# Four expert chunks instead of three, with three routings, own row buffers per chunk and a quartered combine

## The chip, the cores and the metric

The kernel runs on one core of one Trainium2 chip. The metric is the device time of one execution in microseconds (us), the median of several runs. The times of this kernel agree within about 0.3%.

## The reference

16 sequences of 512 tokens with 128 features, so 8192 tokens or 64 tiles of 128 tokens. Two attention layers and two mixture-of-experts layers follow each other, each added to its input. The layers in question are the two expert layers:

```python
logits = x_flat @ gate_w.T                      # 8 experts
probs = jax.nn.softmax(logits / TEMPERATURE, axis=-1)
topk_probs, topk_idx = jax.lax.top_k(probs, TOPK)        # TOPK = 2
hidden = jax.nn.relu(jnp.einsum('th,ehf->tef', x_flat, w1) + b1[None])   # 128 -> 512
all_out = jnp.einsum('tef,efh->teh', hidden, w2) + b2[None]              # 512 -> 128
...
y_flat = jnp.sum(gathered * topk_probs[:, :, None], axis=1)
...
x = x + attn_a(layernorm(x)); x = x + ffn(layernorm(x))
x = x + attn_b(layernorm(x)); x = x + ffn(layernorm(x))
```

All of it is float32.

## The kernel before

`hybrid` (L1505) runs five stages one behind the other, with a barrier between them: `load_phase` (L113), attention A, expert layer 1 (`ffn_phase`, L909), attention B, expert layer 2. The residual x stays in SBUF (`x_sb`), 64 tiles of 128 x 128.

**An expert layer** computes for each token only its two experts. It copies each normalized row twice into a DRAM buffer in which the rows are sorted by expert, runs the experts over tiles of 128 sorted rows ("slots"), stores the results in a second DRAM buffer, and gathers each token's two result rows back. It does this in chunks, `CHUNK_TILES = (20, 32, 12)` tiles of tokens. Since each expert's rows are rounded up to whole tiles, a chunk of n tiles takes 2n + 7 slots (`SLOT_TILES`): 47, 71 and 31, 149 in all.

- **Routing.** VectorE (DVE) normalizes all 64 tiles (L1488), TensorE (PE) transposes them in 16 batches of four tiles (L1196) and multiplies them with the gate (L1205), ScalarE (ACT) copies the transposes. `front(f)` (L1333) is a chain of small DVE operations, each waiting for the one before: softmax, two top choices, counts through two PE products (`count_rows`, L1210), positions `slot_of` (L1413). `front(0)` routes chunk 0, `front(1)` chunks 1 and 2. `find_experts` (L1416) then writes which expert each slot belongs to (`expert_of`).
- **Scatter and gather.** GpSimd (POOL) issues indirect DMAs of one tile of rows each: `scatter(c)` two for each tile of tokens (L1150), `gather(c)` likewise (L1168), in the order scatter 0, scatter 1, gather 0, scatter 2, gather 1, gather 2. Chunks 0 and 2 share their DRAM buffers (`dram[c % 2]`), so chunk 2's loads and scatter wait for gather 0.
- **Slots.** `slot_steps` (L1030) gives each engine the same software pipeline: eight written-out steps, a hardware loop over four steps (`Fori`, L1044), six written-out steps. In a step the queue of SyncE (SP) loads a slot's rows and stores another's result, PE transposes (L1231), multiplies up (L1239, eight matmuls' rows in the profile) and down (L1248, eight), ACT copies and applies relu (L1286, L1293), DVE copies the expert's first weight `f_w_now` (L1439) and adds the bias into `f_ys` (L1445). DVE writes exactly one `f_ys` for each slot. At the head of every group of four steps `begin` loads the expert numbers from `expert_of` into registers (`experts`, L1062; L1068 in the trace), on PE, ACT and twice on DVE. PE, ACT and DVE start the slots only when both routings and `find_experts` are through.
- **Between chunks** SP first stores the last result of a chunk and then issues the first loads of the next (L1105 to L1115), so the pipeline empties and fills again.
- **Combine.** `combine(c, part)` (L1449) multiplies the gathered rows with their gate values and adds them to x (L1459), and in layer 1 takes the statistics for the next normalization (L1472, L1474). Chunk 0's twelve parts are put between slot steps at the end of chunk 1 and the start of chunk 2; chunks 1 and 2 are combined after the last slot. In layer 2 SP stores a chunk of `out` when it is combined (L1120).
- **Zeros.** `load_phase` fills both "sorted" DRAM buffers with zeros through the SP queue (L133), 47 + 71 = 118 tiles of 64 KB. The first load of attention A, the table `rel_bias` (`aa_heads_raw`, L811), comes behind them on the same queue.

## Time and profile before

| | |
|---|---|
| time, median of 3 runs | 3073.25 us (3068.41 to 3075.96) |
| span of the profiled execution, first to last instruction | 3065.2 us |
| expert layer 1, from its first instruction on DVE to attention B's first | 1094.4 to 1584.1 us |
| expert layer 2, likewise to the end | 2577.5 to 3065.2 us |
| busy share: PE, DVE, ACT, POOL | 83%, 64%, 56%, 37% |

Only the span of the profiled execution is known, not a time of its own; it is set beside the median, which is 8.05 us longer, and that difference is taken to lie around the span in every execution. Times in the rows are us from the span's start. Names are those of the program without buffer numbers, `x8` after a name is a count of instructions merged in a row, and what stands in square brackets is the idle time of the engine before the row and what ended it. PEld, SPq and the like are the weight load of PE and the queues of the engines.

### The profile page before, as it was taken

Reading aid. Unit: us, or ns where it says so; the run is one execution under the profiler, and the core shown is the slowest. Engines: PE = TensorE matmul, PEld = TensorE weight load, DVE = VectorE, ACT = ScalarE, POOL = GpSimd, SP = SyncE. Lnnn points to the kernel's source line nnn. Section 1 sums busy time; section 2 is a strip of 40 time slices with the busy share of each in tenths; the row PEclk is TensorE's granted clock in tenths of the full one; section 3 lists DMA queues with packets and bytes.
Section 4 is the critical chain, followed back from the end, with each engine's and each line's share of the span. In section 5 each row is a group of like instructions: output and inputs, shape, how many; then the busy total and the mean of one; then the engine's idle time right before and its main releaser. Section 6 shows DMA issues by size and latency. Waiting matters only on the chain. (4 is left out here: it accounts for less than half of the span.)

```text
span 3065.2 us, 56977 instructions
## 1 busy us (share of the span) xinstructions
PE 2544.0 (83%) x15144; PEld 1266.7 (41%) x15145; DVE 1969.0 (64%) x3815; ACT 1729.2 (56%) x3979; POOL 1144.2 (37%) x1180
## 2 busy tenths in 40 slices
PE   1499999999999865899806999999999997499983
PEld 0123223323333254888701333333333324488872
DVE  3588788888798453233376887787788864432244
ACT  0167667667677623565502767777667774165651
POOL 2156556556555527470751100100001000665246
PEclk9899999999999967999956999999999997599996
DMA  7221111221121022231313121221221202133234
GB/s 188 74 58 61 51 58 47 63 58 47 54 57 53 2 74 81 88 110 57 100 35 83 56 63 51 61 60 48 65 58 49 63 17 62 56 103 96 76 85 116
DMA packets 251546, 205.59 MB, mean 67 GB/s; under 512 B 45200, under 2 KB 230640, under 8 KB 251376
## 3 DMA queue, kind: packets, MB, share of 16 engines
q1 hardware_dynamic: 235008, 170.35, 19.8%
q0 software_dynamic: 16384, 33.59, 3.5%
q14 instruction: 106, 0.87, 0.1%
q8 instruction: 48, 0.79, 0.1%
HBM read 128.23 MB, written 73.62 MB: 66 GB/s over the span
## 5 line engine op out<-in xcount | busy, mean ns | idle before, releaser
L750 DVE TENSOR_REDUCE ab_row_max<-ab_a_ps 128x2 f32<-128x1024 f32 x512 | 619.6, 1218 | 170.8 <-PE ab_a_ps L510 165.9
L589 ACT ACTIVATE aa_probs<-aa_b_ps 128x512 f32<-128x512 f32 x1024 | 558.2, 598 | 301.5 <-PE aa_b_ps L518 298.6
L750 DVE TENSOR_REDUCE aa_row_max<-aa_a_ps 128x2 f32<-128x1024 f32 x512 | 616.5, 1214 | 135.8 <-PE aa_a_ps L510 115.1
L589 ACT ACTIVATE ab_probs<-ab_b_ps 128x512 f32<-128x512 f32 x1024 | 557.9, 598 | 258.3 <-PE ab_b_ps L518 255.4
L625 POOL TENSOR_TENSOR aa_probs<-aa_probs,aa_band 128x576 f32<-128x576 f32 x256 | 360.3, 1407 | 404.8 <-ACT aa_probs L589 404.6
L1293 ACT ACTIVATE f_hiddenT<-f_up_ps,f_small_cols 128x128 f32<-128x128 f32 x1192 | 340.9, 368 | 226.5 <-PE f_down_ps L1248 214.1
L510 PE MATMUL aa_a_ps<-aa_k_stack,aa_q_stack 96*128 96x512 bf16 x1024 | 403.9, 401 | 54.0 <-DVE aa_row_max L750 39.0
L518 PE MATMUL ab_b_ps<-ab_q_stack,ab_k_stack 99*128 99x512 bf16 x1024 | 394.6, 388 | 32.9 <-ACT ab_probs L589 28.6
L510 PE MATMUL ab_a_ps<-ab_k_stack,ab_q_stack 96*128 96x512 bf16 x1024 | 399.6, 397 | 23.9 <-DMA ab_q_stack<-ab_parts_q 14.3
L518 PE MATMUL aa_b_ps<-aa_q_stack,aa_k_stack 99*128 99x512 bf16 x1024 | 396.7, 390 | 17.6 <-ACT aa_probs L589 13.4
L1239 PE MATMUL f_up_ps<-f_xsT,f_w_now 128*128 128x128 f32 x2384 | 339.2, 287 | 25.3 <-DVE f_w_now L1439 22.9
L1168 POOL DMA_INDIRECT f_row_space<-results_dram,f_slot_of x256 | 245.9, 961 | 301.3 <-DMA results_dram<-f_ys 224.8
L1239 PEld LDWEIGHTS f_up_ps<-f_xsT,f_w_now 128*128 128x128 f32 x2384 | 301.0, 198 | 43.9 <-issue 28.6
L1248 PE MATMUL f_down_ps<-f_w,f_hiddenT 128*128 x2384 | 315.2, 276 | 3.6 <-ACT f_hiddenT L1293 3.6
L1150 POOL DMA_INDIRECT sorted_dram<-f_row_space,f_slot_of x256 | 251.4, 982 | 147.5 <-issue 77.4
L1248 PEld LDWEIGHTS f_down_ps<-f_w,f_hiddenT 128*128 128x128 f32 x2384 | 290.2, 192 | 4.7 <-issue 4.7
L1445 DVE TENSOR_TENSOR f_ys<-f_down_ps,f_b_rows 128x128 f32<-128x128 f32 x298 | 86.3, 290 | 311.1 <-PE f_down_ps L1248 310.5
L494 PE MATMUL aa_o_ps<-aa_probs,aa_v_aug 128*9 128x512 f32 x2048 | 275.5, 612 | 6.4 <-POOL aa_probs L627 4.1
L494 PE MATMUL ab_o_ps<-ab_probs,ab_v_aug 128*9 128x512 f32 x2048 | 273.6, 608 | 1.5 <-ACT ab_heads_raw L573 1.5
L1439 DVE COPY f_w_now<-f_w 128x512 f32 x298 | 133.2, 449 | 196.2 <-issue 98.3
L604 POOL TENSOR_TENSOR ab_rest<-ab_proj,ab_q_parts 128x512 f32<-128x512 f32 x16 | 18.5, 1157 | 632.5 <-ACT ab_q_parts L538 632.5
L510 PEld LDWEIGHTS aa_a_ps<-aa_k_stack,aa_q_stack 96*128 96x128 bf16 x1024 | 100.1, 100 | 322.8 <-issue 143.1
(235 smaller groups left out, 2450.3 us busy)
## 6 DMA issues: line engine op xcount, KB each, us to landing
f_xs<-sorted_dram SPq DMA_DIRECT2D x298, 64.0 KB
results_dram<-f_ys SPq DMA_DIRECT2D x298, 64.0 KB
aa_k_stack<-aa_parts_k SPq DMA_DIRECT2D x96, 192.0 KB
aa_q_stack<-aa_parts_q SPq DMA_DIRECT2D x288, 64.0 KB
ab_k_stack<-ab_parts_k SPq DMA_DIRECT2D x96, 192.0 KB
ab_q_stack<-ab_parts_q SPq DMA_DIRECT2D x288, 64.0 KB
f_w<-in_L_ffn_w SPq DMA_DIRECT2D x32, 256.0 KB, 6.1
aa_parts_q<-aa_q_parts SPq DMA_DIRECT2D x16, 384.0 KB, 2.3
```

The lines of the kernel that those rows point to most:

```text
L494: last = nc.tensor.matmul(o_ps[32 * j:32 * j + V_COLS, :], v_aug[which][:, c, h, :], probs[:, h % (2 * GROUP), c, :], start=(c == 0), stop ...
L510: last = nc.tensor.matmul(a_ps[:, c, :], q_stack[1 - par][0:A_ROWS, slot, c * P:(c + 1) * P], k_stack[1 - par][0:A_ROWS, slot, :], start=T ...
L518: nc.tensor.matmul(b_ps[:, c % 2, :], k_stack[par][0:B_ROWS, slot, c * P:(c + 1) * P], q_stack[par][0:B_ROWS, slot, :], start=True, stop=T ...
L589: nc.scalar.activation(probs[:, slot % (2 * GROUP), c, :], b_ps[:, c % 2, :], ACT.Exp).then_inc(exp_done, 1)
L625: nc.gpsimd.tensor_tensor(first, first, table, ALU.mult)
L750: nc.vector.reduce_max(row_max[:, TILES * slot + 2 * i:TILES * slot + 2 * i + 2], a_ps[:, 2 * i:2 * i + 2, :], AX.X).then_inc(max_taken, 1)
L1150: nc.gpsimd.indirect_dma_start(out=xs_dram[c % 2], in_=x_norm[:, CHUNK_START[c] + t, :], in_offset=None, out_offset=bass.IndirectOffsetOnA ...
L1168: nc.gpsimd.indirect_dma_start(out=result(c, i, t), out_offset=None, in_=ys_dram[c % 2], in_offset=bass.IndirectOffsetOnAxis(ap=slots(c, i ...
L1239: last = nc.tensor.matmul(up_ps[:, parity, span], w1_now[:, parity, span], xsT[:, parity, :], start=True, stop=True)
L1248: last = nc.tensor.matmul(down_ps[:, parity, 0:EMBD], hiddenT[:, parity, f * P:(f + 1) * P], w2_sb[:, bass.ds(e, 1), f, :].rearrange("p o ...
L1293: last = nc.scalar.activation(hiddenT[:, parity, span], up_ps[:, parity, span], ACT.Relu, bias=b1_cols[:, bass.ds(e, 1), f])
L1439: nc.vector.tensor_copy(w1_now[:, parity, :], w1_sb[:, bass.ds(e, 1), :].rearrange("p o n -> p (o n)")).then_inc(w1_ready, 1)
```

## The change

- `CHUNK_TILES` becomes (8, 20, 24, 12), so the slots become 23, 47, 55 and 31, 156 in all.
- Three routings: chunk 0, chunk 1, chunks 2 and 3 (`FRONTS`). DVE normalizes 7 batches, routes, finds experts, normalizes 7 more, routes, finds, normalizes 2, routes, finds. The first scatter waits for two batches and the first routing alone.
- Each chunk has its own "sorted" and "results" buffer in DRAM, and all but chunk 1 their own space in SBUF for gathered rows. SP no longer waits for an earlier gather. The zeros grow to 156 tiles in four DMAs.
- POOL's order is scatter 0, 1, 2, gather 0, scatter 3, gather 1, 2, 3.
- Chunk 2 is written out step by step on DVE (`looped=(c != 2)`); on PE, ACT and SP it stays a loop. Combines of chunk 0 (steps 0 on) and chunk 1 (steps 32 on) lie between its steps.
- A combine works by quarters of a chunk, each behind the gathers of its own quarter, and the last chunk of `out` is stored in quarters.

```diff
-CHUNK_TILES = (20, 32, 12)
+CHUNK_TILES = (8, 20, 24, 12)
...
-        FRONTS = [(0, 1), (1, CHUNKS)]
+        FRONTS = [(0, 1), (1, 2), (2, CHUNKS)]
+        NORMED_BEFORE = [0, 7, 14, BATCH]
+        EXP_AFTER = {2: 0, 10: 1}
+        COUNT_AFTER = {5: 0, 12: 1}
...
-        def slot_steps(c, step, begin=lambda c, st, s0: None):
+        def slot_steps(c, step, begin=lambda c, st, s0: None, looped=True):
...
+            if not looped:
+                first = SLOT_TILES[c] + 1
...
-                    if c >= 2:
-                        sp.wait_ge(gathered[c - 2], 16 * 2 * CHUNK_TILES[c - 2])
...
-                pool.wait_ge(x_normed, BATCH)
                 if zeros_stored is not None:
-                    pool.wait_ge(zeros_stored, 32)
+                    pool.wait_ge(zeros_stored, 16 * CHUNKS)
                 scatter(0)
                 scatter(1)
-                for c in range(CHUNKS):
+                scatter(2)
+                gather(0)
+                scatter(3)
+                for c in range(1, CHUNKS):
                     gather(c)
-                    if c + 2 < CHUNKS:
-                        scatter(c + 2)
...
-                def combine(c, part):
+                def combine(c, q, part):
+                    quarter = CHUNK_TILES[c] // QUARTERS
+                    tiles = range(q * quarter, (q + 1) * quarter)
                     if part == 0:
-                        dve.wait_ge(gathered[c], 16 * 2 * len(tiles))
+                        dve.wait_ge(gathered[c][q], 16 * 2 * quarter)
...
+                    if c == 2 and 0 <= s0 < QUARTERS * parts:
+                        combine(0, s0 // parts, s0 % parts)
+                    if c == 2 and 0 <= s0 - COMBINE_LATE < QUARTERS * parts:
+                        combine(1, (s0 - COMBINE_LATE) // parts, (s0 - COMBINE_LATE) % parts)
...
-                front(0)
-                front(1)
-                find_experts()
+                for f in range(len(FRONTS)):
+                    normalize(f)
+                    front(f)
+                    find_experts(f)
...
-                    slot_steps(c, step_and_combine, begin)(dve)
-                for c in range(1, CHUNKS):
-                    for part in range(COMBINE_PARTS):
-                        combine(c, part)
+                    slot_steps(c, step_and_combine, begin, looped=(c != 2))(dve)
+                for c in range(2, CHUNKS):
+                    for q in range(QUARTERS):
+                        for part in range(parts):
+                            combine(c, q, part)
...
-        rows_dram = [[nc.dram_tensor(f"{n}_dram{i}", (max(SLOT_TILES[i::2]) * P, EMBD), F32, kind="Internal").ap()
-                      for i in range(2)] for n in ("sorted", "results")]
+        rows_dram = [[nc.dram_tensor(f"{n}_dram{c}", (SLOT_TILES[c] * P, EMBD), F32, kind="Internal").ap()
+                      for c in range(CHUNKS)] for n in ("sorted", "results")]
```

**SP's queue at the start of the program**, before and after; `aa_heads_raw` is the table that attention A begins with.

```order
1 L128 DMA x_sb<-in_L_attn_a_hidden_states 128x16x128 x4
2 L133 DMA sorted_dram<-zeros 128x47x128
3 L133 DMA sorted_dram<-zeros 128x71x128
4 L123 UNCONDITIONAL_BRANCH
5 L808 UNCONDITIONAL_BRANCH
6 L811 DMA aa_heads_raw<-in_L_attn_a_rel_bias 16x32x1
```

```order
1 L129 DMA x_sb<-in_L_attn_a_hidden_states 128x16x128 x4
2 L134 DMA sorted_dram<-zeros 128x23x128
3 L134 DMA sorted_dram<-zeros 128x47x128
4 L134 DMA sorted_dram<-zeros 128x55x128
5 L134 DMA sorted_dram<-zeros 128x31x128
6 L124 UNCONDITIONAL_BRANCH
7 L809 UNCONDITIONAL_BRANCH
8 L812 DMA aa_heads_raw<-in_L_attn_a_rel_bias 16x32x1
```

Ahead of the table stand 156 tiles of zeros now instead of 118.

**DVE at the end of the first routing**, before and after. `f_slot_of` holds the positions that the scatter needs, `f_row_space<-x_sb` is the normalization of a tile, and `f_top<-f_down_ps` opens the next routing.

```order
543 L1411 TENSOR_TENSOR f_key<-f_pick,f_place 128x160
544 L1412 TENSOR_REDUCE f_slot_f<-f_key 128x20
545 L1411 TENSOR_TENSOR f_key<-f_pick,f_place 128x160
546 L1412 TENSOR_REDUCE f_slot_f<-f_key 128x20
547 L1413 CAST f_slot_of<-f_slot_f 128x2x20
548 L1350 TENSOR_REDUCE f_top<-f_down_ps 128x44
```

```order
541 L1422 TENSOR_TENSOR f_key<-f_pick,f_place 128x64
542 L1423 TENSOR_REDUCE f_slot_f<-f_key 128x8
543 L1424 CAST f_slot_of<-f_slot_f 128x2x8
544 L1432 TENSOR_TENSOR f_past<-f_slot_tile,f_end_tile 1x184
545 L1436 TENSOR_REDUCE f_expert_f<-f_past 1x23
546 L1437 TENSOR_SCALAR f_expert_of<-f_expert_f 1x23
547 L1497 TENSOR_SCALAR f_row_space<-x_sb,mv_all,rstd 128x128 x28
548 L1361 TENSOR_REDUCE f_top<-f_down_ps 128x20
```

The normalization of 28 tiles has moved from ahead of the first routing to behind it, and a third routing follows further down.

**DVE inside the slots of layer 1**: a piece of a group between the loop's steps before (its branch and loads), and the group boundary in the written-out chunk 2 now. `f_expert_of` loads fill registers with expert numbers.

```order
711 L1445 TENSOR_TENSOR f_ys<-f_down_ps,f_b_rows 128x128
712 L1044 UNCONDITIONAL_BRANCH
713 L1044 ISA
714 L1068 TENSOR_LOAD f_expert_of
715 L1068 ISA
716 L1068 TENSOR_LOAD f_expert_of
717 L66 REGISTER_ALU
718 L1439 ISA
719 L1439 COPY f_w_now<-f_w 128x512
```

```order
988 L1452 COPY f_w_now<-f_w 128x512
989 L1458 ISA
990 L1458 TENSOR_TENSOR f_ys<-f_down_ps,f_b_rows 128x128
991 L1471 SCALAR_TENSOR_TENSOR x_sb<-f_row_space,f_gates,x_sb 128x128 x5
992 L1080 TENSOR_LOAD f_expert_of x2
993 L1452 ISA
994 L1452 COPY f_w_now<-f_w 128x512
```

The branch and the register arithmetic are gone in chunk 2, and a part of a combine stands directly ahead of the two loads.

## Rows read from the trace of the kernel before

**Rows 1.** DMA view of 0 to 110 us: GB/s in 40 slices of 2.75 us.

```profile
GB/s 9 274 289 291 290 290 319 348 348 326 301 294 290 290 288 94 0 31 330 218 67 4 85 25 67 22 28 32 26 71 48 28 0 0 0 0 8 135 143 127
```

**Rows 2.** Timeline of the start: start, duration, engine, line, what, wait before.

```profile
42.96 0.17 DVE L886 TENSOR_SCALAR aa_heads_raw<-aa_heads_raw 16x32 f32<-16x32 f32 x1 [17.89 <-DMA aa_heads_raw<-in_L_attn_a_rel_bias]
```

**Rows 3.** Timeline of DVE, layer 1's routing up to its first slot.

```profile
1099.45 16.50 DVE L1488 TENSOR_SCALAR f_row_space<-x_sb,mv_all,rstd 128x128 f32<-128x128 f32 x64
...
1130.21 0.19 DVE L1413 CAST f_slot_of<-f_slot_f 128x40 int32<-128x40 f32 x1
1142.77 0.53 DVE L1350 TENSOR_REDUCE f_top<-f_down_ps 128x44 f32<-128x352 f32 x1 [12.38 <-PE f_down_ps L1205]
...
1170.77 0.76 DVE L1439 COPY f_w_now<-f_w 128x512 f32 x2 [1.29 <-issue]
```

**Rows 4.** Timeline of PE, layer 1: the first slot's up product.

```profile
1187.79 1.92 PE L1239 MATMUL f_up_ps<-f_xsT,f_w_now 128*128 128x128 f32 x8
```

**Rows 5.** Timeline of DVE, layer 2: f_ys four slots apart in chunk 0.

```profile
2697.73 0.29 DVE L1445 TENSOR_TENSOR f_ys<-f_down_ps,f_b_rows 128x128 f32<-128x128 f32 x1 [1.86 <-PE f_down_ps L1248]
...
2706.65 0.29 DVE L1445 TENSOR_TENSOR f_ys<-f_down_ps,f_b_rows 128x128 f32<-128x128 f32 x1 [1.86 <-PE f_down_ps L1248]
```

**Rows 6.** Likewise: first and last f_ys of chunk 0, first of chunk 1.

```profile
2675.73 0.29 DVE L1445 TENSOR_TENSOR f_ys<-f_down_ps,f_b_rows 128x128 f32<-128x128 f32 x1 [1.47 <-PE f_down_ps L1248]
...
2775.01 0.29 DVE L1445 TENSOR_TENSOR f_ys<-f_down_ps,f_b_rows 128x128 f32<-128x128 f32 x1 [1.45 <-PE f_down_ps L1248]
...
2784.30 0.29 DVE L1445 TENSOR_TENSOR f_ys<-f_down_ps,f_b_rows 128x128 f32<-128x128 f32 x1 [2.11 <-PE f_down_ps L1248]
```

**Rows 7.** Likewise: four slots apart in chunk 1, then in chunk 2.

```profile
2832.57 0.29 DVE L1445 TENSOR_TENSOR f_ys<-f_down_ps,f_b_rows 128x128 f32<-128x128 f32 x1 [1.64 <-PE f_down_ps L1248]
...
2841.31 0.29 DVE L1445 TENSOR_TENSOR f_ys<-f_down_ps,f_b_rows 128x128 f32<-128x128 f32 x1 [1.86 <-PE f_down_ps L1248]
...
2962.44 0.29 DVE L1445 TENSOR_TENSOR f_ys<-f_down_ps,f_b_rows 128x128 f32<-128x128 f32 x1 [1.86 <-PE f_down_ps L1248]
...
2971.78 0.29 DVE L1445 TENSOR_TENSOR f_ys<-f_down_ps,f_b_rows 128x128 f32<-128x128 f32 x1 [1.66 <-PE f_down_ps L1248]
```

**Rows 8.** Register loads of line 1068, ns min/median/max: chunk 1, then chunk 2.

```profile
L1068 PEldq TENSOR_LOAD <-f_expert_of x6: 329/334/335, 2870.2 to 2914.0; - x6
...
L1068 DVEq TENSOR_LOAD <-f_expert_of x10: 958/972/1045, 2957.3 to 2995.8; - x10
```

**Rows 9.** Timeline of DVE, layer 2: inside a group, then across a written-out boundary.

```profile
3001.72 0.29 DVE L1445 TENSOR_TENSOR f_ys<-f_down_ps,f_b_rows 128x128 f32<-128x128 f32 x1 [1.12 <-PE f_down_ps L1248]
...
3003.61 0.29 DVE L1445 TENSOR_TENSOR f_ys<-f_down_ps,f_b_rows 128x128 f32<-128x128 f32 x1 [1.24 <-PE f_down_ps L1248]
...
3006.12 0.28 DVE L1445 TENSOR_TENSOR f_ys<-f_down_ps,f_b_rows 128x128 f32<-128x128 f32 x1
```

**Rows 10.** Likewise: with a combine part of five tiles ahead of the loads.

```profile
2946.58 0.29 DVE L1445 TENSOR_TENSOR f_ys<-f_down_ps,f_b_rows 128x128 f32<-128x128 f32 x1 [1.32 <-PE f_down_ps L1248]
...
2950.92 0.27 DVE L1445 TENSOR_TENSOR f_ys<-f_down_ps,f_b_rows 128x128 f32<-128x128 f32 x1
```

**Rows 11.** Timeline of DVE, layer 2: the last f_ys, and the last combine.

```profile
3014.85 0.29 DVE L1445 TENSOR_TENSOR f_ys<-f_down_ps,f_b_rows 128x128 f32<-128x128 f32 x1 [1.45 <-PE f_down_ps L1248]
...
3052.73 7.27 DVE L1459 SCALAR_TENSOR_TENSOR x_sb<-f_row_space,f_gates,x_sb 128x128 f32<-128x128 f32 x24 [11.23 <-DMA f_row_space<-results_dram,f_slot_of]
```

**Rows 12.** Chain that ended last: the last two gathers on POOL.

```profile
3048.94 0.95 POOL f_row_space L1168
...
3050.20 2.43 DMA f_row_space<-results_dram,f_slot_of
```

**Rows 13.** Timeline of DVE, layer 1: its last f_ys, and the last statistics.

```profile
1538.08 0.29 DVE L1445 TENSOR_TENSOR f_ys<-f_down_ps,f_b_rows 128x128 f32<-128x128 f32 x1 [1.45 <-PE f_down_ps L1248]
...
1579.17 2.55 DVE L1472 BATCH_NORM_STATS2 f_stats<-x_sb 128x6 f32<-128x128 f32 x12
1581.76 1.06 DVE L1474 BATCH_NORM_AGGREGATE mv_all<-f_stats 128x2 f32<-128x6 f32 x12
```

## What the change will do to the time, predicted ahead of the run

> **What bounds the kernel now.** I read the chain that ended last first. It spends its time in the two expert layers on four things in turn: the routing on DVE, the scatter of chunk 0 on POOL, the slots, and the gathers behind the last slot. Attention is not touched. So the question is what each of these four becomes, and what the change adds elsewhere. The timelines of DVE and PE then give the pieces.
>
> Routing: DVE normalizes 64 tiles in 16.5 us, has chunk 0's positions 30.9 us after its start (1130.4 - 1099.45), waits for PE's last batch, begins the second routing at 43.3 us and is ready for the slots at 71.3 us (1170.77) [rows 3]. PE's first up product comes at 88.3 us [rows 4]: 17 us pass in which only chunk 0's scatter is awaited.
>
> Slots: in the loops DVE's f_ys come 8.92 us apart for four slots in chunk 0, 8.74 in chunk 1 and 9.34 in chunk 2 [rows 5, 7]. I take that difference as one of the register loads: they last 0.33 us where the first expert number's index is a multiple of four and 0.97 elsewhere [rows 8]; chunk 1 starts at slot 47, so PE and one of DVE's two loads are fast, chunk 2 starts at 118 and has none. Between chunks lies a bubble: 9.29 us from the last f_ys of chunk 0 to the first of chunk 1 [rows 6], where about 2.2 is the pace.
>
> End: in layer 2 the last f_ys is at 3014.85, the last add ends at 3060.0, 45.1 us later [rows 11]; POOL is still busy with chunk 1's gathers when the slots end. In layer 1 the adds end at 1579.1, 41.1 us behind its last f_ys [rows 13].
>
> **The change, part by part.** Signs are against before.
>
> Zeros. 38 more tiles of 64 KB are 2.49 MB. In the stretch of the zeros, 11 to 41 us, the DMA engines move about 308 GB/s [rows 1], so these take 8.1 us. Attention A's first load stands behind them in the same queue, and DVE waits 17.89 us for it, until 42.96 [rows 2]; everything follows from that, nothing covers it: **+8.1 us**, bounds 0 (if the load were served out of turn) and 9 (at 274 GB/s).
>
> Start of the slots, per layer. The first routing needs only 8 tiles: 28 tiles are normalized at 7.2 us (16.5 / 64 each), the chain over 64 columns is shorter, but its counts stand on PE behind batch 5 and batch 4's gate product, at PE's 2.45 us a batch about 14.7 us; I get the positions at 20.4 us instead of 30.9. That lets the scatter of 16 DMAs end near 42 us. But the slots do not wait for it alone: DVE now does three routings ahead of its first slot. Normalization of 7 batches follows at 21.3 (done 28.5), and PE, which would have batch 7 at 18, waits for it till 22.5. The second routing (20 tiles, 14.6 us as before's first) starts at 28.5, loses 2.5 us to the exponential, which ACT does only behind batch 10's copy, and ends with its experts at 46.9. Then 8 tiles of normalization; PE's batches 14 and 15 come only now, and the third routing starts at 54.9. Before, 44 tiles took 28.0 us from 1142.77 to the first weight copy [rows 3]; 36 tiles with two chunks' experts should take 24.3, to 79.2. PE's first up product then follows at about 79.8 instead of 88.3: **-8.5 us per layer**, bounds -4 and -12. The cover that hid DVE's routing, the scatter, is gone; DVE's chain is what is late next. The later scatters (40 DMAs from 46.5, ending at 98; the next 48 at 159) are ahead of the slots that need them (about 135 and 243).
>
> One chunk more and 7 slots more, per layer. Chunk 0 of before lasts 108.57 us from first f_ys to first f_ys [rows 6]; nine loop passes are 80.3, so a chunk costs **+28.3** beyond its loop passes (head, tail, bubble, 11 slots). Loop passes: before 9 + 15 + 5 in the three chunks, 9 x 8.92 + 15 x 8.74 + 5 x 9.34 = 258.1. Now the chunks start at slots 0, 23, 70 and 125. The first has 3 passes at 8.92, the second 9 with chunk 1's favourable index at 8.74, the last 5 with DVE's loads slow at 9.34. The third has 11 groups, unfavourable like chunk 2 before, with DVE written out but PE and ACT looped. Written out on all engines, the boundary interval was 2.51 us [rows 9] and a group about 8.7; looped it is 9.34; I take 8.8, near the former, since DVE's copy is what PE waits for there, bounds 8.7 and 9.34. Sum 26.8 + 78.7 + 96.8 + 46.7 = 249.0, so **-9.1**, bounds -10 and -3.
>
> Combine inside the slots. A part of five tiles directly ahead of the two loads makes the interval 4.34 us instead of 2.51 [rows 9, 10], since it delays loads that are already on DVE's path; elsewhere in a group it is nearly hidden (+0.4 for two such parts). Every fourth step now has such a part: in layer 2 two groups for chunk 1 (2 x 2.2) and two for chunk 0 with two tiles (2 x 0.7), 5.9; in layer 1, where statistics double the parts, 4 x 1.9 + 4 x 0.7 = 10.3. By the same prices the twelve parts before cost about 4.4 and 7.4. **+1.5** in layer 2, **+2.9** in layer 1; bounds -5 and +8 each, the upper one if all of chunk 1's adds lay open.
>
> So the last f_ys moves by -8.5 + 28.3 - 9.1 + 1.5 = +12.2 in layer 2 and +13.6 in layer 1.
>
> Behind the last slot. Chunk 2's 48 gathers (60.5 us) end before chunk 3's slots (about 76 us), so POOL comes to the last 24 gathers at once. From layer 1, 41.1 - 23 x 1.26 - 2.5 - 7.3 = 2.3 us lie between last f_ys and first gather; the spacing 1.26 and landing 2.43 are in [rows 12]. New: 2.6 + 29.0 + 2.5 and six adds of 0.303 [rows 11], 1.8, make 35.9. Layer 2: 35.9 - 45.1 = **-9.2**, and the store of 3 tiles instead of 12, which with the end of the program takes the 5.2 us from the last add to the span's end, some **-1.7**. Layer 1: 35.9 - 41.1 = **-5.2**, and three quarters of the statistics, 3.6 us [rows 13], **-2.7**. There DVE still has chunk 2's 24 tiles to combine, about 21 us, and the first three quarters; by my count it is done 4 us before the last gather lands.
>
> **Sum.** Layer 2: 12.2 - 10.9 = +1.3. Layer 1: 13.6 - 7.9 = +5.7. With 8.1 for the zeros: +15.1, a span of 3080.3, and with the 8.05 us between span and median 3088.
>
> **Two rules of the skill.** The trace's loads last 0.33 or 0.97 us [rows 8]. The Trainium skill ("DMA: Bandwidth & Descriptors", Latency and other measured facts) gives a floor of about 600 ns for such a load; the short ones contradict it, and if all took 0.6 the third chunk would gain some 0.7 a group, 8 us a layer. The same skill ("Runtime: NRT & Kernel Launch", Instruction fetch mechanics) says that a taken branch to code outside the fetched window stalls the engine, and that kernels prefer to be unrolled; what that would give here is the first rival.
>
> **Rivals.** (a) The loop itself is the stall. Where a group had no loop and a fast index, I saw no stall at all; if DVE written out brought chunk 2 to PE's bare pace, four times the 1.90 us between f_ys inside a group [rows 9], its groups would cost 7.6, -13.2 per layer, and the time would be 3088 - 26.4 = 3062, faster by 0.4%. It decides from 8.0 a group on. Against it: PE and ACT keep loop and slow loads. (b) DVE has room: the combine parts cost nothing (-16.2 in both layers), or else the zeros' 8.1 are hidden; then 3072 to 3080, no measurable change. For it: DVE waits 1.2 to 1.9 us per slot on PE. Against it: [rows 10]. (c) DVE becomes the bound of chunk 2: adds and statistics of 28 tiles, 16 and 24 us, lie open; +10 and +13 more, 3111. (d) The change doesn't do what it says: three routings with PE and ACT waiting between them end no earlier than the scatter did; +17, 3105.
>
> **How the numbers follow.** Forecast 3088 with its own range 3078 to 3098: 0.50. (a) 0.10, (b) 0.20, (c) 0.11, (d) 0.09. A measurement of this kernel tells 0.3%, 9.2 us, from no change. Faster: (a), 0.10. Within: (b) and a tenth of the rest, 0.28. Slower 0.62. The range leaves out half of (a) and of (c): 3066 to 3105.
>
> **What would show it.** The first DVE operation on rel_bias near 51 us; PE's first up product 80 us after the first normalization, with DVE and not the scatter ahead of it; f_ys 8.8 us per four in chunk 2 and over 10 where chunk 1 is combined; three bubbles of 9 to 10 us; 31 us of gathers behind the last slot; six adds at the end. The sum is wrong first of all if chunk 2's groups are far from 8.8, or the table's load does not move.

## The result: 3085 us, near the forecast, but by other terms

The changed kernel takes 3085.38 us (median of 7 runs, 3077.61 to 3092.02), the kernel before, run beside it, 3070.12 (3063.26 to 3075.96). The ratio is 1.0052, with a 95% interval of 1.0035 to 1.0069: slower by 0.5%. The forecast was 3088. The total was right and its composition was not, so the sum came out by luck; the experiments below ask what each term was.

The profiled execution of the changed kernel has a span of 3075.9 us and a time of 3077.61, so 1.7 us lie around its span and not the 8.05 that the prediction set. It was also the fastest of the seven: its span is 10.7 us longer than that before, while the medians differ by 15.3, and where the other 4.6 us lie no trace shows. Cutting both traces at the first instruction of each stage on DVE (the computation of `var`) gives:

| stage | before | after | difference | forecast |
|---|---|---|---|---|
| start to attention A | 80.25 | 94.52 | +14.3 | +8.1 |
| attention A | 1014.1 | 1012.2 | -1.9 | 0 |
| expert layer 1 | 489.7 | 503.3 | +13.6 | +5.7 |
| attention B | 993.4 | 966.8 | **-26.5** | 0 |
| expert layer 2 | 487.7 | 499.1 | +11.3 | +1.3 |

What the change touches cost 39.2 us, where 15.1 were forecast. Attention B, of which no line was changed, gave 26.5 back. One profiled execution stands behind each stage, and the slots of an expert layer differ by up to 3 us between executions with the same slots: those of layer 2 in the kernel before took 339.1 us here and 342.5 and 342.3 in e1 and e8, which leave them as they were.

### The profile page after: what moved, and what is told of

Read it like the earlier page. It is cut to its first block and busy times, and to the rows that moved or that the text cites. A ratio compares the mean times of both kernels' runs of the same rounds, so it can differ in the third digit from the quotient of the medians.

```text
span 3075.9 us, 57662 instructions
## 1 busy us (share of the span) xinstructions
PE 2568.2 (83%) x15390; PEld 1301.1 (42%) x15391; DVE 1997.3 (65%) x3915; ACT 1745.3 (57%) x4051; POOL 1144.2 (37%) x1180
## 5 line engine op out<-in xcount | busy, mean ns | idle before, releaser
L1304 ACT ACTIVATE f_hiddenT<-f_up_ps,f_small_cols 128x128 f32<-128x128 f32 x1248 | 356.3, 369 | 289.4 <-PE f_down_ps L1259 245.8
L1250 PE MATMUL f_up_ps<-f_xsT,f_w_now 128*128 128x128 f32 x2496 | 359.8, 289 | 68.8 <-DVE f_w_now L1452 64.3
L519 PE MATMUL ab_b_ps<-ab_q_stack,ab_k_stack 99*128 99x512 bf16 x1024 | 391.1, 385 | 17.9 <-ACT ab_probs L590 13.6
L1250 PEld LDWEIGHTS f_up_ps<-f_xsT,f_w_now 128*128 128x128 f32 x2496 | 319.2, 200 | 89.0 <-DVE f_w_now L1452 36.0
L1259 PE MATMUL f_down_ps<-f_w,f_hiddenT 128*128 x2496 | 330.3, 276 | 4.5 <-ACT f_hiddenT L1304 4.5
L1259 PEld LDWEIGHTS f_down_ps<-f_w,f_hiddenT 128*128 128x128 f32 x2496 | 304.2, 192 | 6.1 <-issue 6.1
L495 PE MATMUL ab_o_ps<-ab_probs,ab_v_aug 128*9 128x512 f32 x2048 | 267.1, 595 | 1.5 <-ACT ab_heads_raw L574 1.5
```

Source lines behind the costliest of these rows:

```text
L495: last = nc.tensor.matmul(o_ps[32 * j:32 * j + V_COLS, :], v_aug[which][:, c, h, :], probs[:, h % (2 * GROUP), c, :], start=(c == 0), stop ...
L519: nc.tensor.matmul(b_ps[:, c % 2, :], k_stack[par][0:B_ROWS, slot, c * P:(c + 1) * P], q_stack[par][0:B_ROWS, slot, :], start=True, stop=T ...
L1250: last = nc.tensor.matmul(up_ps[:, parity, span], w1_now[:, parity, span], xsT[:, parity, :], start=True, stop=True)
L1259: last = nc.tensor.matmul(down_ps[:, parity, 0:EMBD], hiddenT[:, parity, f * P:(f + 1) * P], w2_sb[:, bass.ds(e, 1), f, :].rearrange("p o ...
L1304: last = nc.scalar.activation(hiddenT[:, parity, span], up_ps[:, parity, span], ACT.Relu, bias=b1_cols[:, bass.ds(e, 1), f])
```

## The profile after

**Start.** Timelines of SP, DVE and POOL (start, duration, engine, line, what, and in brackets the wait before it).

```profile
11.06 30.23 SPq L134 DMA_DIRECT2D sorted_dram<-zeros  x4
42.13 6.14 SPq L812 DMA_DIRECT2D aa_heads_raw<-in_L_attn_a_rel_bias  x1
...
51.59 0.28 DVE L887 TENSOR_SCALAR aa_heads_raw<-aa_heads_raw 16x32 f32<-16x32 f32 x1 [26.83 <-DMA aa_heads_raw<-in_L_attn_a_rel_bias]
52.11 3.32 DVE L889 TENSOR_SCALAR aa_heads_raw<-aa_heads_raw,aa_largest 16x32 f32<-16x32 f32 x1
55.46 5.26 DVE L892 COPY aa_heads_outT<-aa_heads_raw 16x128 f32<-16x128 f32 x32
...
51.89 6.99 POOL L856 MEMSET aa_q_stack<- 32x4096 f32 x2
```

The table comes at 51.59 instead of 42.96 [rows 2]: +8.6, near the +8.1 of the forecast. But SP issues the zeros until 41.3, so the barrier of the loading stage falls at 42.1 instead of 26.2, and POOL's memsets start behind it. Before, they were over at 42.88, just as the table landed. Now they run beside DVE: an operation of 0.23 us takes 3.32, the 32 copies 5.26 instead of 2.30. The operation ends at 55.43, and the first of the two memsets, which take 3.5 us each from 51.89 on, at about 55.4. The Trainium skill ("SBUF — State Buffer", SBUF: two separate sides) says that GpSimd shares a pair of ports with those DVE operations that use two, and that whichever starts first holds it for its whole instruction; the 3.32 us and the common end agree with that.

**Start of the slots.** PE, layer 1: its first up product.

```profile
1190.83 1.44 PE L1250 MATMUL f_up_ps<-f_xsT,f_w_now 128*128 128x128 f32 x5 [12.33 <-DVE f_w_now L1452]
```

It is 79.3 us behind the first normalization (1111.57) instead of 88.3 [rows 3, 4], and the row names DVE as what it waits for, as forecast.

**Slots.** DVE, layer 2: the first and the last f_ys, and between them a group boundary without and one with a part of the combine directly ahead of the loads.

```profile
2666.97 0.29 DVE L1458 TENSOR_TENSOR f_ys<-f_down_ps,f_b_rows 128x128 f32<-128x128 f32 x1 [2.10 <-PE f_down_ps L1259]
...
2876.41 0.29 DVE L1458 TENSOR_TENSOR f_ys<-f_down_ps,f_b_rows 128x128 f32<-128x128 f32 x1 [1.27 <-PE f_down_ps L1259]
2878.61 0.43 DVE L1452 COPY f_w_now<-f_w 128x512 f32 x1 [1.91 <-PE f_up_ps L1250]
2879.00 0.29 DVE L1458 TENSOR_TENSOR f_ys<-f_down_ps,f_b_rows 128x128 f32<-128x128 f32 x1
...
2903.01 0.28 DVE L1458 TENSOR_TENSOR f_ys<-f_down_ps,f_b_rows 128x128 f32<-128x128 f32 x1
2903.22 1.39 DVE L1471 SCALAR_TENSOR_TENSOR x_sb<-f_row_space,f_gates,x_sb 128x128 f32<-128x128 f32 x5
2906.76 0.43 DVE L1452 COPY f_w_now<-f_w 128x512 f32 x1 [2.15 <-issue]
2907.10 0.28 DVE L1458 TENSOR_TENSOR f_ys<-f_down_ps,f_b_rows 128x128 f32<-128x128 f32 x1
...
3032.53 0.29 DVE L1458 TENSOR_TENSOR f_ys<-f_down_ps,f_b_rows 128x128 f32<-128x128 f32 x1 [1.45 <-PE f_down_ps L1259]
```

Chunk 2's groups of four slots without a part take 8.8 us, as forecast (they answer to [rows 7]). From first to last f_ys the slots take 365.6 us instead of 339.1 [rows 6, 11], and 370.5 instead of 344.1 in layer 1: +26.4 both times, where +20.7 and +22.1 were forecast (in layer 2 it would be some 3 us less against e1 or e8). The three bubbles are 9.3 to 10.6 us.

**End.** POOL's last gather and DVE's last adds in layer 2; then the same in layer 1, with what comes next.

```profile
3064.66 0.95 POOL L1181 DMA_INDIRECT f_row_space<-results_dram,f_slot_of  x1 [0.30 <-issue]
...
3067.14 1.79 DVE L1471 SCALAR_TENSOR_TENSOR x_sb<-f_row_space,f_gates,x_sb 128x128 f32<-128x128 f32 x6 [5.68 <-DMA f_row_space<-results_dram,f_slot_of]
...
1598.71 0.94 POOL L1181 DMA_INDIRECT f_row_space<-results_dram,f_slot_of  x1 [0.30 <-issue]
1609.98 3.50 POOL L314 MEMSET ab_k_stack<- 32x4096 f32 x1 [10.33 <-POOLq L82]
...
1603.81 0.31 DVE L1477 BATCH_NORM_AGGREGATE mv_all<-f_stats 128x2 f32<-128x6 f32 x3
1610.02 3.52 DVE L176 TENSOR_SCALAR ab__var<-mv_all 128x64 f32<-128x64 f32 x1 [5.89 <-PEq L82]
```

Six adds close each layer, as forecast. But behind them 5.9 us pass in layer 1 in which only a barrier is awaited, where it was 1.3 before. From the start of POOL's last gather to the end of the stage it is 11.3 and 11.2 us in the two layers; before, 14.8 and 15.0, with 24 adds in that time [rows 11, 12].

**Attention B.** The waits of ACT, grouped (engine, line, for what: us in all, times, longest), in the kernel before:

```profile
ACT ab_heads_raw L573 <- issue: 14.5, 5, 3.5
```

and the timelines of ACT and PE at one of the five places:

```profile
1838.81 0.59 ACT L573 COPY ab_heads_raw<-ab_o_ps 128x512 f32<-128x512 f32 x1 [3.47 <-issue]
...
1839.95 0.39 PE L518 MATMUL ab_b_ps<-ab_q_stack,ab_k_stack 99*128 99x512 bf16 x1 [3.81 <-ACT ab_probs L589]
```

The five are 113 to 115 us apart, one for each time that ACT's hardware loop of attention B begins anew, and the copy is the first row of the loop. The trace shows nothing that ACT waits for. In the changed kernel there is none. By stretches of 100 us (busy time of PE, PEld, DVE, ACT, POOL, then PE's granted clock), first before, then after:

```profile
1800.00:1900.00 100.00, 95.20 (x529) 31.50 (x528) 80.08 (x122) 70.12 (x132) 8.12 (x7) 0.98 0.21 59
```

```profile
1800.00:1900.00 100.00, 99.00 (x557) 33.68 (x555) 83.02 (x126) 74.73 (x142) 9.30 (x8) 1.00 0.20 59
```

PE is busy 99% of the time in this stage where nothing stalls it, so a wait of PE is lost. Its five waits, 2.9 to 3.8 us each, make 16.2 us together. The other 10 of the 26.5 lie between them. The granted clock fell too, to 0.98 instead of 1.00 of 2.4 GHz in these stretches; how much of the 10 us that makes no run separates.

## Experiments on attention: where a loop stands in the program

The change adds instructions to the first expert layer, and with them the whole later program moves. Counted from its start, ACT's loop of attention B (315 instructions) begins at 1437 in the compiled program before and at 1620 after.

**e1.** The kernel before, with ACT's code moved and nothing else.

```diff
                 for c in range(CHUNKS):
                     slot_steps(c, step, begin)(act)
+                if out_dram is None:
+                    for _ in range(2 * 183):
+                        act.wait_ge(experts_ready, 1)
```

> The kernel before with 366 more waits on ACT, already satisfied, behind its last slot of the first expert layer, where ACT has nothing else to do for 41 us; they become 183 instructions. ACT's loop of attention B then begins at instruction 1620 of its program, as in the changed kernel, instead of 1437. Theory (place of the code): the five stalls of 2.6 to 3.5 us ahead of ACT's first copy of heads_raw in a pass are gone, PE's clock in attention B is 1.00 in every stretch, and that stage takes 967 us instead of 993; total about -26 us, 3044. Rival (the stalls come from data, transfers or chance of a run): attention B stays at 993 and the total at 3070. Everything else is unchanged.

Measured: 3045.78 us, 0.9913 of the kernel before (0.9879 to 0.9946). Attention B takes 967.9 us, no wait for issue is left on ACT, and the clock is 1.00:

```profile
1800.00:1900.00 100.00, 98.79 (x559) 33.06 (x560) 83.78 (x127) 73.93 (x141) 8.13 (x7) 1.00 0.23 64
```

**e2.** The same on the changed kernel, 73 instructions, to 1693 = 1437 + 256.

> The reverse on the changed kernel: 146 waits on ACT, already satisfied, at the same place, 73 instructions, so that its loop of attention B begins at instruction 1693, which is the number before (1437) plus 256. Theory (place of the code counts modulo 256): the five stalls come back, attention B takes about 993 us again instead of 967, total +26, 3111. Rival (the changed kernel lost the stalls for another reason, or the place does not repeat with 256): attention B stays at 967 and the total at 3085.

Measured: 3114.28 us against 3085.38. Attention B takes 988.3 us instead of 966.8, a little less than the 993 expected, and the five waits are back:

```profile
ACT ab_heads_raw L574 <- issue: 13.4, 5, 2.8
```

Moved to the place it has after, the loop of the kernel before gains 25.5 us in attention B; moved to the old place and 256 on, that of the changed kernel loses 21.5. So the gain came from where the loop stands and from nothing that the change does. That the place counts modulo 256 rests on this one pair, 1437 and 1693, and a shorter period isn't excluded. The Trainium skill ("Runtime: NRT & Kernel Launch", Instruction fetch mechanics) says that an engine's instruction memory is filled in blocks of 256 instructions of which two are held, and that a taken branch to code outside them waits for a fetch. A wait at the branch of a long loop, and its return 256 instructions further on, fit that. But with the blocks counted from the program's start, ACT's loop of 315 lies in two of them at 157 (1437), where it stalls, as well as at 84 (1620) and at 135 (attention A), where it doesn't. So the runs don't bear out that the number of blocks decides, and why 157 is a bad place stays open.

**e3.** DVE shows such waits in attention A, in both kernels, the longer ones at the first row behind its loop's branch. The grouped waits of DVE in the changed kernel:

```profile
DVE aa_row_max L751 <- issue: 19.1, 5, 4.1
DVE aa_x_norm L642 <- issue: 8.8, 5, 2.9
```

```diff
                         nc.vector.bn_aggr(mv_all[:, n, :], stats[:, n, :])
+                for _ in range(2 * 110):
+                    dve.wait_ge(stats_done, LOADS)
```

> The changed kernel with 220 waits on DVE, already satisfied, at the end of the loading stage, where DVE waits for the zeros anyway: 110 instructions, so DVE's loop of attention A begins at instruction 424 instead of 314 of its program (168 instead of 58 modulo 256, as DVE's loop of attention B in the kernel before, which shows no stall). In both kernels DVE shows a wait of 3.5 to 4.4 us that the profile puts down to issue ahead of row_max once per pass of attention A, and PE waits 3.4 to 3.8 us for it. Theory (the same cause as on ACT): these are gone and attention A goes from 1012 us to about 990. Rival (another cause, or covered): attention A stays at 1012. Should attention B get longer, its loop on DVE has moved too (19 to 129 modulo 256).

Measured: 3049.06 us. Attention A takes 983.7 us instead of 1012.2, more than expected, since the second wait of each pass goes too (19.1 and 8.8 us above, 27.9 together). Both rows are gone from the waits, and the clock is back (changed kernel, then e3):

```profile
400.00:500.00 100.00, 93.72 (x504) 31.14 (x505) 81.30 (x110) 67.77 (x128) 57.08 (x62) 0.95 0.18 54
```

```profile
400.00:500.00 100.00, 97.55 (x551) 33.16 (x548) 87.97 (x119) 73.47 (x139) 60.75 (x65) 1.00 0.19 54
```

The medians differ by 36 us, the spans by 26.8. These waits are not equally long in every execution: attention A took 1012 to 1023 us in the profiled runs that have them, 983 to 985 in the five that have not.

## Experiments on the terms of the prediction

**e4.** Zeros out of the loading stage.

```diff
-                for dram in sorted_dram:
-                    tiles = dram.rearrange("(s p) e -> p s e", p=P)
-                    sp.dma_start(tiles, zeros[:]...).then_inc(zeros_stored, 16)
...
+                zero(sp, 0)
                 for e in range(EXPERTS):
                     sp.dma_start(w1_sb[:, e, :], w1[e]).then_inc(weights_loaded[e], 16)
...
+                for c in range(1, CHUNKS):
+                    zero(sp, c)
...
                     pool.wait_ge(routed, front_of(c) + 1)
+                    if zeros_at:
+                        pool.wait_ge(zeros_at[c], 16)
```

> The changed kernel with the zeros issued in the first expert layer instead of the loading stage: chunk 0's ahead of the weights, the others behind them, each chunk with a semaphore of its own that its scatter awaits. Theory (the zeros cost their whole time at the front, and what they cost there is the barrier behind them): the first instruction on rel_bias comes near 28 us instead of 51.6, the first normalization of attention A near 72 instead of 94.5, and the first expert layer loses at most 3 us, since the DMA engines are nearly idle from its 20th microsecond; total -20 us, 3065. Rival (the weights and the scatters collide with the zeros in the expert layer): its first up product comes more than 5 us later than 79.3 us behind the first normalization, and half of the gain is lost. With POOL's 14 us of memsets then beside DVE's copies of the table, as in the changed kernel and not as before, the stage from rel_bias to the first normalization stays near 43 us instead of 37.

Measured: 3066.94 us, -18.4. The table is there at 27.67, attention A begins at 73.4 instead of 94.5, and the first up product of layer 1 stays 79.3 us behind the start of the normalization (1176.50 and 1097.22). The layer as a whole is 2.9 us longer, and that is chunk 2's slots, 130.6 instead of 127.6 us, which e2 and e7 show as well; so nothing of it can be put down to the zeros. From table to attention A it takes 45.7 us, more than the 43 expected: now both of POOL's pairs of memsets lie beside DVE's work, and the operation of 0.23 us again takes 3.32:

```profile
29.23 3.32 DVE L885 TENSOR_SCALAR aa_heads_raw<-aa_heads_raw,aa_largest 16x32 f32<-16x32 f32 x1
32.59 6.26 DVE L888 COPY aa_heads_outT<-aa_heads_raw 16x128 f32<-16x128 f32 x32
...
25.45 7.07 POOL L835 MEMSET aa_k_stack<- 32x4096 f32 x2 [23.76 <-POOLq L82]
```

That POOL's memsets are what slows DVE is read from when it happens: before, after and in e4. No run took the memsets away and left the rest.

**e5.** All register loads at a multiple of four.

```diff
-        expert_of = sb("expert_of", [1, SLOT_START[-1]], I32)
+        COPY = -(-SLOT_START[-1] // RING) * RING
+        expert_of = sb("expert_of", [1, RING * COPY], I32)
...
-            n = st.at(lambda s: number(c, ahead)(s) + steps[0] - s0)
+            r = (number(c, ahead)(s0) + steps[0] - s0) % RING
+            n = st.at(lambda s: number(c, ahead)(s) + steps[0] - s0 - r + r * COPY)
...
+                    for r in range(RING):
+                        lo, hi = max(SLOT_START[c0], r), SLOT_START[c1]
+                        nc.vector.tensor_scalar(expert_of[:, r * COPY + lo - r:r * COPY + hi - r], ...)
```

> The changed kernel with the list of expert numbers kept in four copies, each shifted by one place, so that every register load of the slots begins at an index that is a multiple of four. Theory of the prediction (a load lasts 0.33 us there and 0.97 elsewhere, and DVE's two loads at the start of a group of four are on the path): every load lasts 0.33; groups that have one slow DVE load (8.8 us) fall to about 8.2, those of the last chunk (9.6, two slow) to about 8.3; with some 42 groups and heads per layer about -28 us per layer, total -56, 3029. Rival 1 (the short and the long loads have another cause, or the loop and its branch are the stall): load times stay mixed and the groups stay at 8.8; total 3085 plus 1 for the three more DVE instructions per routing. Rival 2 (PE's pace takes over at once): groups not below 8.6.

Measured: 3019.08 us, 0.9850 of the kernel before (0.9814 to 0.9886) and 66 us less than the changed kernel; layer 1 is 31.0 us shorter, layer 2 32.6. The loads of layer 2 (ns min/median/max), changed kernel and e5:

```profile
L1080 DVEq TENSOR_LOAD <-f_expert_of x84: 310/966/1196, 2658.9 to 3029.9; - x84
```

```profile
L1082 DVEq TENSOR_LOAD <-f_expert_of x84: 319/344/895, 2634.3 to 2971.6; - x84
```

The groups of layer 2 fall from 8.8 to 8.05 (looped chunk 1, where one of DVE's two loads was slow), from 8.8 to 7.71 (chunk 2, written out on DVE, where both were) and from 9.6 to 8.2 (looped chunk 3, where both were). The loads of PE and ACT became short as well, so e5 doesn't tell how much of this is DVE's. Rivals 1 and 2 of this run are out. The prediction's reading of [rows 8], which the Trainium skill's floor of about 600 ns for such a load ("DMA: Bandwidth & Descriptors", Latency and other measured facts) spoke against, holds: 84 loads with a median of 344 ns.

**e6.** Parts of the combine away from the loads.

```diff
-                    if c == 2 and 0 <= s0 < QUARTERS * parts:
-                        combine(0, s0 // parts, s0 % parts)
...
+                    for done, begins in ((0, 0), (1, COMBINE_LATE)):
+                        places = [s for s in range(begins, SLOT_TILES[2]) if s % RING != 1][:QUARTERS * parts]
+                        if c == 2 and s0 in places:
+                            part = places.index(s0)
+                            combine(done, part // parts, part % parts)
```

> The changed kernel with the parts of the combine in chunk 2 put behind three of every four slots only, never behind the slot that is directly ahead of DVE's two register loads (so they reach over 21 slots for 16 parts, over 11 for 8). In the changed kernel the groups with parts took together 10.6 us more than 8.8 each in layer 1 and 7.4 in layer 2. Theory of the prediction (only the part directly ahead of the loads costs): a quarter of that stays, -8 us in layer 1 and -5 in layer 2, total -13, 3072. Rival (DVE's work itself does not fit beside PE's slots, wherever it stands): the same sum spread over more groups, total 3085.

Measured: 3073.96 us, -11.4. Chunk 2 takes 119.4 instead of 127.6 us in layer 1 and 119.3 instead of 124.4 in layer 2: -8.2 and -5.1. In layer 1 the changed kernel's 127.6 was a fast one; e2, e3, e4 and e7 have 128.8 to 130.6. The boundary that took 4.09 us above (2903.01 to 2907.10) takes 2.47:

```profile
2905.53 0.28 DVE L1458 TENSOR_TENSOR f_ys<-f_down_ps,f_b_rows 128x128 f32<-128x128 f32 x1
2907.53 0.43 DVE L1452 COPY f_w_now<-f_w 128x512 f32 x1 [1.72 <-PE f_up_ps L1250]
2908.00 0.29 DVE L1458 TENSOR_TENSOR f_ys<-f_down_ps,f_b_rows 128x128 f32<-128x128 f32 x1
```

**e7.** More work between the last landing and the last adds.

```diff
                         dve.wait_ge(gathered[c][q], 16 * 2 * quarter)
+                        if (c, q) == (CHUNKS - 1, QUARTERS - 1):
+                            for _ in range(6):
+                                link(nc.vector.tensor_copy(counts_b[:], counts_a[:]))
```

> The changed kernel with six more DVE copies (128x512, one after the other, about 0.55 us each, 3.3 in all) between the landing of the last quarter's gathers and its six adds, in both layers. In the kernel before, 14.8 us lie between the start of POOL's last gather and the end of the first expert layer, in the changed kernel 11.3; the second layer has 15.0 and 11.2. Theory (POOL needs some 10 us behind its last gather before the layer can end, and DVE's adds only have to fit into them): nothing changes, 11.3 and 11.2 stay, total 3085. Rival (the adds, statistics and stores are the end of the chain): each layer ends 3.3 us later, total 3092.

Measured: 3088.48 us, within the spread of the changed kernel's 3085.38. The ends tell more: both layers end 11.31 and 11.21 us behind the start of the last gather, as without the copies, and layer 2 43.4 us behind its last f_ys, as without them (3051.76 to 3095.2). Layer 1:

```profile
1614.29 2.73 DVE L1470 COPY f_counts_b<-f_counts_a 128x512 f32<-128x512 f32 x6 [4.67 <-DMA f_row_space<-results_dram,f_slot_of]
1617.06 1.79 DVE L1474 SCALAR_TENSOR_TENSOR x_sb<-f_row_space,f_gates,x_sb 128x128 f32<-128x128 f32 x6
...
1622.99 3.52 DVE L176 TENSOR_SCALAR ab__var<-mv_all 128x64 f32<-128x64 f32 x1 [3.08 <-PEq L82]
```

The 2.73 us come off the wait for the barrier, 3.08 instead of 5.89. (The profiled span is longer by 19.3 us: 10.7 in attention A, whose waits vary, 3.7 in attention B, and 3.0 and 2.1 in the slots of chunk 2. The 3.0 stand in e2 and e4 too, without any copies; the rest I can't explain.) What POOL does in the 10.3 us behind its last gather the trace doesn't show, and no run settles it.

**e8.** The quartered end alone, on the kernel before.

```diff
-                            ).then_inc(gathered[c], 16)
+                            ).then_inc(quarters[t * 4 // CHUNK_TILES[c]] if c == CHUNKS - 1 else gathered[c], 16)
...
+                for q in range(4):
+                    dve.wait_ge(quarters[q], 16 * 2 * n)
```

> The kernel before with one part of the change alone: the results of its last chunk (12 tiles) are awaited, added, counted in the statistics and stored in quarters. By the prediction's terms this is worth 7.2 us in layer 2 and 8.2 in layer 1, total -15, 3055. By the theory of the run before (layer's end not earlier than 11.3 us behind the start of POOL's last gather, which stays where it was): -3.7 in layer 2 and -3.6 in layer 1, total -7, 3063. Slots and attention are unchanged.

Measured: 3060.90 us, 0.9979 (0.9961 to 0.9998). Layer 1 is 3.4 us shorter, layer 2 2.4, and they end 11.9 and 11.2 us behind the start of the last gather, 2.9 and 3.9 sooner than before. The prediction's 8.2 and 7.2 are refuted. In layer 1 DVE's last statistics end only 1.3 us ahead of the end, so there DVE closes the stage and not POOL.

## Do the gains add up, and is the change worth it then?

**e9** puts e3 to e6 together; ACT's loop already stands well.

> The changed kernel with the five edits together: zeros in the first expert layer, expert numbers in four shifted copies, parts of the combine away from the loads, ACT's loop of attention B at instruction 1620, DVE's loops at 424 (attention A) and 2216 (attention B; 168 modulo 256). The waits that move DVE's loops stand where DVE waits for a barrier. By the stages measured one at a time: 73.4 to the first normalization, 984 attention A, 503.3 - 31.0 - 8.8 + 2.9 = 466.4 first expert layer, 969 attention B, 499.1 - 32.6 - 5.9 = 460.6 second expert layer; span 2953, median about 2957. Rival (the gains overlap, since a faster chunk makes POOL's scatters and gathers the bound): up to 10 us a layer are missing, 2975.

Measured: 2953.64 us, 0.9613 (0.9596 to 0.9630), span 2951.9. Its stages are 73.5, 982.9, 464.9, 966.6 and 464.0, the span that was expected to within 1.1 us; the second layer is 3.4 us above its part.

**e10** does the same on the kernel before.

> The kernel before (three chunks, two routings) with the same edits: zeros in the first expert layer, aligned loads, last chunk in quarters, ACT's loop at 1620, DVE's loops at 424 and 1960 (168 modulo 256). Theory 1 (its slots stay the chain): 73.4 + 984 + 486.3 - 29 + 3 + 969 + 485.3 - 29 = 2943, so three chunks stay ahead of four by 10. Theory 2 (POOL becomes the chain): chunk 2 lasts about 59 us instead of 68.3, while the 64 gathers of chunk 1 need 81 from its last f_ys, so the last 24 gathers begin about 9 us later against the slots: 2961, and four chunks, whose third has 48 gathers (60.5 us), are as fast or faster.

Measured: 2974.01 us, span 2975.9, longer than both theories. The waits that I had added to move DVE's loop stood on the path, between DVE's last statistics and the barrier:

```profile
1522.70 0.31 DVE L1544 BATCH_NORM_AGGREGATE mv_all<-f_stats 128x2 f32<-128x6 f32 x3
1537.85 3.52 DVE L171 TENSOR_SCALAR ab__var<-mv_all 128x64 f32<-128x64 f32 x1 [14.84 <-PEq L81]
```

Of the 14.8 us some 13.7 are these 138 instructions, 0.10 each, and the rest is the barrier.

**e12** takes them off the path.

```diff
+                if out_dram is None:
+                    for _ in range(2 * 99):
+                        dve.wait_ge(routed, 1)
                 for c in range(1, CHUNKS - 1):
                     for part in range(COMBINE_PARTS):
```

> The kernel e10 again, with the waits that only move DVE's code taken off its path. In e10 the 276 waits behind DVE's last add of the first expert layer took 14.8 us, from 1523.0 to 1537.85, on the path. Here 198 waits (99 instructions) stand ahead of the combine of chunk 1, where DVE waits 12 us for its gathers anyway; DVE's loop of attention B begins at instruction 1921 (129 modulo 256, as in the third experiment, without a stall). Expected: the first expert layer then ends 11.3 to 11.9 us behind the start of POOL's last gather, 13.7 us earlier, span 2962 as theory 2 of e10 had it, 8 to 10 us slower than e9. Rival (three chunks are as fast as four once the artefact is gone): within 3 us of e9's 2952.

Measured: 2962.74 us, 0.9646 (0.9628 to 0.9664), span 2959.6: theory 2 of e10. Layer 1 ends 12.1 us behind the start of the last gather. POOL, layer 2, the first row of e12's chunk 1 gathers, then the rows of e9's chunks 2 and 3:

```profile
2837.66 1.12 POOL L1186 DMA_INDIRECT f_row_space<-results_dram,f_slot_of  x1 [73.66 <-DMA results_dram<-f_ys]
```

```profile
2841.11 0.95 POOL L1193 DMA_INDIRECT f_row_space<-results_dram,f_slot_of  x1 [65.76 <-DMA results_dram<-f_ys]
2911.15 0.97 POOL L1193 DMA_INDIRECT f_row_space<-results_dram,f_slot_of  x1 [9.61 <-DMA results_dram<-f_ys]
```

With three chunks all 88 gathers follow each other without a wait, and the layer ends 54.9 us behind its last f_ys (2904.69). With four, POOL has to wait for chunk 3's last result, idle for 9.6 us, and the layer ends 43.4 us behind its last f_ys (2908.51). The slots of three chunks are through 6.7 us sooner after the start of the layer, the end comes 4.8 us later.

So the four chunks, which cost 39.6 us beside e1 (3085.38 against 3045.78, both with attention B undisturbed), come out 9.1 us ahead by the medians once loads, combine and zeros are put right. Less of that belongs to the chunks than it seems. The profiled spans differ by 7.7 us, of which the expert layers have 1.2 and 4.8 and attention A 2.0. And of layer 2's 4.8, 3.1 are the pace of e12's chunk 1, where a group takes 8.27 us and in e10, with the same slots, 8.05; the granted clock is 1.00 in both, and no run explains it. Besides, e12 keeps its combine at the old places, and the last group of its chunk 1, ahead of POOL's gathers, takes 8.76 where that of e9 takes 7.9; a move like e6's was not tried there. That four chunks are no longer behind is shown; how far they are ahead is open within some us.

**e11.** DVE written out in all chunks (`looped=False`).

> The kernel e9 with DVE's slots written out in all four chunks instead of in chunk 2 alone (PE and ACT keep their loops). With aligned loads a group of chunk 2 without a part of the combine took 7.71 us (layer 2) and 7.83 (layer 1), a group of the looped chunk 1 8.06 and 8.28. Theory (the loop's branch on DVE is what is left there): 17 looped groups per layer become 0.35 to 0.45 us shorter, -6 and -8 us, about 14 us less than e9. Rival (the difference is PE's or ACT's): no change.

Measured: 2944.15 us, 0.9582 (0.9564 to 0.9600), 9.5 less than e9, the fastest kernel here. Four slots apart in chunk 1 of layer 2, e9 and then e11:

```profile
2664.55 0.29 DVE L1473 TENSOR_TENSOR f_ys<-f_down_ps,f_b_rows 128x128 f32<-128x128 f32 x1
...
2672.65 0.29 DVE L1473 TENSOR_TENSOR f_ys<-f_down_ps,f_b_rows 128x128 f32<-128x128 f32 x1
```

```profile
2664.79 0.29 DVE L1473 TENSOR_TENSOR f_ys<-f_down_ps,f_b_rows 128x128 f32<-128x128 f32 x1 [1.38 <-PE f_down_ps L1269]
...
2672.58 0.29 DVE L1473 TENSOR_TENSOR f_ys<-f_down_ps,f_b_rows 128x128 f32<-128x128 f32 x1 [1.33 <-PE f_down_ps L1269]
```

Groups fall to 7.8 us in all chunks (where no part of the combine stands); layer 1 gains 5.0 and layer 2 7.6. Less than the 14 expected, since e9's looped groups stood at 8.05 to 8.2 already in layer 1, where I had taken e5's 8.28, and fall to 7.8 and not to 7.7. The stages gain 12.6 us and the medians 9.5.

## Why the prediction was right in its sum and wrong in its terms

- **Zeros, +8.1: mis-sized, +14.3.** The load of the table moved by 8.6 us, near the 8.1 that 2.49 MB and 308 GB/s give. That "everything follows from that" was wrong: the stage's barrier moved by 16 us, and with it POOL's memsets came to lie beside DVE's chain, +5.7.
- **Start of the slots, -8.5 per layer: right,** -9.4 and -7.9 from the first normalization to the first f_ys, for the reason given, DVE's chain (79.3 us; 79.8 forecast).
- **One more chunk +28.3, loop passes -9.1: right.** Without the combine these terms leave +19.2; measured without it, +20.2 and +19.5. That short loads sit at multiples of four, on which the prices of the passes rest, is what e5 shows.
- **Combine, +1.5 and +2.9: mis-sized, +6.2 and +6.9.** The parts in chunk 2 cost 7.4 and 10.6 us (groups above 8.8), near the 5.9 and 10.3 counted. But I took 4.4 and 7.4 off for the twelve parts before by the same price, and those had cost 1.2 and 3.7 (2.6 in layer 2 of e1 and e8): most of them stood in the written-out end of chunk 1, where groups were not above 8.82. The mechanism, a part directly ahead of the loads, is what e6 shows.
- **Behind the last slot, -10.9 and -7.9: mis-sized, -7.0 and -3.2.** Gathers and adds came as counted (2.63, 29.5, 1.79 us). The adds, statistics and stores taken away had covered POOL's own 10.3 us, which then were the end (e7; layer 2 of e8). I had written of a cover in the first part of the layer and not looked for one here.
- **Attention, 0: wrong.** "Attention is not touched" holds for its code and not for its place. This gave -26.5 in B (e1, e2) and was in none of the rivals.
- **Rivals.** (a) did not come: written out, chunk 2 took 8.8 a group, since its loads were still slow. But the loop costs something of its own: with both of DVE's loads slow, the looped chunk 3 takes 9.6 where chunk 2 takes 8.8, and with the loads short it is 8.05 against 7.71 (e5, layer 2) and 8.05 to 8.2 against 7.8 (e9 and e11). So what (a) named is real, and the loads stood ahead of it. (b), (c) and (d) did not come either.

Three terms too small by 24 us together (the zeros, the combine and what lies behind the last slot) and one unforeseen gain of 28 in the two attentions made a sum that fits: that is luck. The forecast's 0.62 for slower was borne out by the total. With its terms as measured and attention untouched, the time would have been 3112; e2, which takes the gain in attention B away, measures 3114.

## What to carry to other kernels

Where a hardware loop has some three hundred instructions (315 and 278 here), compare the stages that a change does not touch before crediting or blaming the change, and look for waits put down to issue at the first row of each pass: one may be had or lost by any edit ahead of it, and some idle instructions off the path move it, if they don't stand ahead of a barrier that waits for them (e10). Load registers from an address of which the index is a multiple of four elements, or keep shifted copies. When work is taken from the end of a stage, ask what else runs beside it, and let the freed time be bounded by that.

## What the runs showed of the hardware that I had not expected

- A loop of 315 instructions on ACT, or of 278 on DVE, waits 2.4 to 4.9 us at its branch at some places of the program and nothing at others. One bad place on ACT was bad again 256 instructions further on. Five such branches, with what follows them in the pass, cost 21 to 28 us in a stage that PE bounds.
- A register load from SBUF lasts mostly 0.33 us with an index of a multiple of four and 0.97 otherwise (medians 344 and 966 ns on DVE in layer 2); making all of them short, on PE, ACT and DVE, was worth 31 to 33 us a layer.
- Behind POOL's last indirect DMA 10.3 us passed until the stage ended (11.2 to 11.3 us from its start, in both layers of nine traces; none of the others is below 11.1), and 2.73 us more work on DVE in that time changed nothing. What POOL does in it is open.
- Beside POOL's memset of 3.5 us an operation of DVE of 0.23 us took 3.32.
- Waits that are already satisfied cost about 0.10 us for an instruction on DVE, which holds two of them.
